# New instruction orders and a new table of selection steps in an eight-core audio tower

### What is the reference?

```python
h = tok(x)                               # two tanh layers, square, two tanh layers, conv of 15 taps, stride 2: 375 -> 188 tokens
h = h + attn0(layernorm(h))              # 32 heads of 2, causal, softmax
h = h + moe(layernorm(h))                # 16 experts, top 2, all experts computed, layernorm inside
h = h + attn1(layernorm(h))              # 8 heads of 8; for each row of 188 scores only the 56 largest count
h = h + ffn(layernorm(h))                # top 94 of 188 tokens by a router, 93 of them get the gelu block

# inside attn1
k_val = int(N * K_RATIO)                                  # 188 * 0.3 = 56
attn = jnp.einsum('bhnd,bhmd->bhnm', q, k) * scale
_, top_idx = jax.lax.top_k(attn, k_val)
mask = mask.at[bi, hi, ni, top_idx].set(0.0)              # minus infinity elsewhere
attn = jax.nn.softmax(attn + mask, axis=-1)
```

### What was edited?

The instructions of each engine stay the same; the four order lists and `FILLS` are replaced. On TensorE's list five tokens that stand for no instruction (`x:n.16`) are gone. Left out below are most lines of the lists of TensorE, ScalarE and GpSimd; VectorE's list is whole, and of the table the first three lines, all zeros in both, are left out.

```diff
 PE_ORDER = """
-x:1.16 x:0.16 x:4.16 x:3.16 x:2.16 tok:0.0 tok:0.1 tok:0.2 wc:0.0 tok:0.3 wc:0.1 tok:0.4 tok:0.5 tok:0.12 v0:0
...
-tok:3.12 a:2.0 tok:3.13 a:2.1 x:2.17 v1:0 a:2.2 a:2.3 val:0.2 moeT:2 a:2.4 val:0.3 a:2.5 a:2.6 val:0.4 a:2.7 val:0.5
-a:2.8 val:0.6 hn2T:2 a:2.9 qk1:2 val:0.7 a:2.10 a:2.11 val:0.8 a:2.12 val:0.9 a:2.13 val:0.10 a:2.14 a:2.15 val:0.11
...
-val:0.15 score:1.4 hn1T:3 rows:3.0 score:1.5 score:1.6 score:1.7 val:0.16 rows:3.1 y1T:0 rows:3.2 gate:3 yn1T:0
-rows:3.3 proj1:0 rows:3.4 rows:3.5 gT:3 rows:3.6 v1:1 x:3.0 x:3.1 rows:3.7 x:3.2 h3T:0 v0:3 route:0 ffz0:0 x:3.3
-x:3.4 x:3.5 ffz1:0 x:3.6 x:3.7 x:3.8 x:3.9 ffo:0 x:3.10 ffT:0 x:3.11 x:3.12 x:3.13 val:1.0 x:3.14 x:3.15 val:1.1
...
-val:2.13 val:2.14 spread:0 val:2.15 spread:1 val:2.16 y1T:2 yn1T:2 proj1:2 h3T:2 route:2 ffz0:2 ffz1:2 spread:2
-ffo:2 ffT:2 val:3.0 val:3.1 val:3.2 val:3.3 val:3.4 val:3.5 val:3.6 val:3.7 val:3.8 val:3.9 val:3.10 val:3.11
-val:3.12 val:3.13 val:3.14 val:3.15 val:3.16 y1T:3 yn1T:3 proj1:3 h3T:3 route:3 ffz0:3 ffz1:3 spread:3 ffo:3 ffT:3
+tok:0.0 tok:0.1 tok:0.2 wc:0.0 tok:0.3 tok:0.4 tok:0.5 tok:0.12 tok:0.13 tok:1.0 tok:1.1 v0:0 wc:0.1 tok:1.2 tok:1.3
...
+val:0.2 val:0.3 a:2.4 a:2.5 val:0.4 a:2.6 a:2.7 val:0.5 a:2.8 hn2T:2 a:2.9 val:0.6 qk1:2 val:0.7 a:2.10 val:0.8 a:2.11
+a:2.12 val:0.9 a:2.13 val:0.10 a:2.14 val:0.11 a:2.15 a:2.16 val:0.12 a:2.17 heads:1 y0T:3 yn0T:3 val:0.13 score:1.0
...
+y1T:0 score:1.5 rows:3.3 yn1T:0 score:1.6 gT:3 score:1.7 rows:3.4 proj1:0 x:3.0 rows:3.5 rows:3.6 h3T:0 x:3.1 rows:3.7
+x:3.2 v0:3 v1:1 x:3.3 x:3.4 x:3.5 route:0 x:3.6 x:3.7 x:3.8 ffz0:0 x:3.9 x:3.10 x:3.11 ffz1:0 x:3.12 ffo:0 ffT:0
+x:3.13 val:1.0 x:3.14 x:3.15 val:1.1 a:3.0 val:1.2 x:3.17 a:3.1 moeT:3 a:3.2 val:1.3 a:3.3 a:3.4 val:1.4 a:3.5 a:3.6
...
+val:2.15 score:3.5 val:2.16 y1T:2 yn1T:2 proj1:2 h3T:2 route:2 score:3.6 score:3.7 ffz0:2 ffz1:2 v1:3 ffo:2 ffT:2
+val:3.0 val:3.1 val:3.2 val:3.3 val:3.4 val:3.5 val:3.6 val:3.7 val:3.8 val:3.9 val:3.10 spread:0 val:3.11 spread:1
+val:3.12 spread:2 val:3.13 val:3.14 val:3.15 val:3.16 y1T:3 yn1T:3 proj1:3 h3T:3 route:3 ffz0:3 spread:3 ffz1:3 ffo:3
+ffT:3
...
 ACT_ORDER = """
...
-x:1.3 rows:1.6 x:1.4 x:1.5 rf:0 rows:1.7 x:1.6 x:1.7 tok:2.12 hn2T:0 x:1.8 x:1.9 v0:1 hs:0 x:1.10 rg:0 x:1.11
-tok:2.13 x:1.12 x:1.13 keys1:0.0 x:1.14 x:1.15 rb:2 a:1.0 keys1:0.1 moec:1 a:1.1 keys1:0.2 a:1.2 fheads:0 a:1.3 rd:1
-a:1.4 score:0.0 a:1.5 rf:1 a:1.6 a:1.7 exps:0.0 a:1.8 parts:2.0 a:1.9 hn2T:1 a:1.10 score:0.1 a:1.11 hs:1 exps:0.1
-rg:1 score:0.2 a:1.12 exps:0.2 score:0.3 keys1:1.0 a:1.13 keys1:1.1 a:1.14 keys1:1.2 exps:0.3 un:0.0 a:1.15 fheads:1
...
+rows:1.6 rf:0 x:1.6 x:1.7 rows:1.7 x:1.8 x:1.9 hn2T:0 v0:1 x:1.10 tok:2.12 x:1.11 x:1.12 hs:0 x:1.13 x:1.14 rg:0
+x:1.15 a:1.0 keys1:0.0 moec:1 tok:2.13 keys1:0.1 a:1.1 keys1:0.2 a:1.2 fheads:0 rd:1 a:1.3 rb:2 a:1.4 a:1.5 score:0.0
+rf:1 a:1.6 a:1.7 score:0.1 a:1.8 hn2T:1 a:1.9 exps:0.0 hs:1 a:1.10 rg:1 score:0.2 a:1.11 parts:2.0 keys1:1.0 a:1.12
+keys1:1.1 score:0.3 a:1.13 keys1:1.2 a:1.14 exps:0.1 fheads:1 a:1.15 score:0.4 y0T:2 score:0.5 parts:2.1 score:0.6
+exps:0.2 score:0.7 parts:2.2 rows:2.0 yn0T:2 exps:0.3 rows:2.1 rows:2.2 rows:2.3 rc:2 hn1T:2 un:0.0 rows:2.4 exps:0.4
...
 POOL_ORDER = """
...
-fgains:0 x:1.12 x:1.13 sq:2 x:1.14 x:1.15 frests:0.0 frests:0.1 keep:0 fgains:1 frests:1.0 frests:1.1 kept:0.0 f1:2
-f2:2 kept:0.1 h1b:2 kept:0.2 x:2.0 x:2.1 x:2.2 x:2.3 kept:0.3 x:2.4 x:2.5 x:2.6 x:2.7 x:2.8 x:2.9 kept:0.4 x:2.10
...
-x:4.0 x:4.1 x:4.2 x:4.3 x:4.4 x:4.5 x:4.6 x:4.7 kept:2.1 x:4.8 x:4.9 residual:1 keep:2 x:4.10 x:4.11 x:4.12 x:4.13 x:4.14
-x:4.15 kept:2.2 kept:2.3 kept:2.4 gains:3 rests:3.0 rests:3.1 kept:2.5 kept:2.6 kept:2.7 residual:2 keep:3 kept:3.0 kept:3.1
-kept:3.2 kept:3.3 kept:3.4 kept:3.5 kept:3.6
...
+x:1.12 x:1.13 x:1.14 x:1.15 fgains:0 frests:0.0 frests:0.1 sq:2 fgains:1 frests:1.0 frests:1.1 f1:2 f2:2 h1b:2 x:2.0
+x:2.1 x:2.2 x:2.3 x:2.4 kept:0.0 x:2.5 x:2.6 kept:0.1 x:2.7 kept:0.2 x:2.8 x:2.9 x:2.10 x:2.11 x:2.12 x:2.13 keep:0
...
+x:4.1 x:4.2 x:4.3 keep:2 x:4.4 x:4.5 x:4.6 x:4.7 x:4.8 kept:2.0 kept:2.1 x:4.9 x:4.10 x:4.11 x:4.12 x:4.13 residual:1
+x:4.14 x:4.15 kept:2.2 kept:2.3 kept:2.4 gains:3 order:0 rests:3.0 kept:2.5 rests:3.1 kept:2.6 kept:2.7 kept:3.0
+residual:2 kept:3.1 kept:3.2 kept:3.3 kept:3.4 kept:3.5 kept:3.6 keep:3
...
 DVE_ORDER = """
-nt:0 sc:0 lc:0.0 fk:0 lc:0.1 lc:0.2 frow:0.1 frow:0.3 frow:0.5 frow:0.7 nt:1 yn:0 sc:1 h1:0 lg:0 G:0 yn:1 h1:1 nt:2
-lg:1 G:1 mx:0 nh:0 fq:0 sc:2 mx:1 max:0.0 max:0.1 nh:1 max:0.2 fq:1 max:0.3 max:0.4 max:0.5 max:0.6 max:0.7 yn:2
-h1:2 lg:2 G:2 nt:3 sc:3 mx:2 nh:2 yn:3 max:1.0 h1:3 max:1.1 max:1.2 max:1.3 max:1.4 max:1.5 max:1.6 max:1.7 ba:0
-lg:3 G:3 bn:0 mx:3 nh:3 yn:4 h1:4 max:2.0 max:2.1 max:2.2 max:2.3 lg:4 max:2.4 G:4 max:2.5 max:2.6 max:2.7 ba:1 bn:1
-mx:4 nh:4 max:3.0 max:3.1 max:3.2 max:3.3 max:3.4 max:3.5 max:3.6 max:3.7 ba:2 bn:2 lk:0 ch:0.0 ch:0.1 ch:0.2 ch:0.3
-ch:0.4 ch:0.5 ch:0.6 ch:0.7 ch:0.8 ch:0.9 ch:0.10 ch:0.11 ch:1.0 ch:1.1 ch:1.2 ch:1.3 ch:1.4 ch:1.5 ch:1.6 ch:1.7
-ch:1.8 ch:1.9 ch:1.10 ch:1.11 ba:3 ch:2.0 ch:2.1 ch:2.2 ch:2.3 ch:2.4 ch:2.5 ch:2.6 ch:2.7 ch:2.8 ch:2.9 ch:2.10
-ch:2.11 bn:3 ch:3.0 ch:3.1 ch:3.2 ch:3.3 ch:3.4 ch:3.5 ch:3.6 ch:3.7 ch:3.8 ch:3.9 ch:3.10 ch:3.11 rest:0
+nt:0 sc:0 lc:0.0 fk:0 lc:0.1 lc:0.2 frow:0.1 frow:0.3 nt:1 frow:0.5 frow:0.7 yn:0 sc:1 h1:0 lg:0 G:0 yn:1 h1:1 nt:2
+lg:1 G:1 mx:0 nh:0 fq:0 mx:1 max:0.0 sc:2 nh:1 max:0.1 fq:1 max:0.2 max:0.3 max:0.4 max:0.5 max:0.6 yn:2 h1:2 max:0.7
+lg:2 G:2 nt:3 sc:3 mx:2 nh:2 yn:3 max:1.0 h1:3 lg:3 max:1.1 ba:0 max:1.2 max:1.3 G:3 max:1.4 max:1.5 max:1.6 max:1.7
+bn:0 mx:3 nh:3 yn:4 h1:4 max:2.0 max:2.1 max:2.2 max:2.3 lg:4 max:2.4 G:4 ba:1 bn:1 max:2.5 mx:4 max:2.6 nh:4 max:2.7
+max:3.0 max:3.1 max:3.2 max:3.3 ba:2 max:3.4 bn:2 max:3.5 max:3.6 max:3.7 lk:0 ch:0.0 ch:0.1 ch:0.2 ch:0.3 ch:0.4
+ch:0.5 ch:0.6 ch:0.7 ch:0.8 ch:0.9 ch:0.10 ch:0.11 ch:1.0 ch:1.1 ch:1.2 ch:1.3 ch:1.4 ba:3 ch:1.5 ch:1.6 ch:1.7 ch:1.8
+ch:1.9 bn:3 ch:1.10 ch:1.11 ch:2.0 ch:2.1 ch:2.2 ch:2.3 ch:2.4 ch:2.5 ch:2.6 ch:2.7 ch:2.8 ch:2.9 ch:2.10 ch:2.11
+ch:3.0 ch:3.1 ch:3.2 ch:3.3 ch:3.4 ch:3.5 ch:3.6 ch:3.7 ch:3.8 ch:3.9 ch:3.10 ch:3.11 rest:0
 """
 
...
 FILLS = [
...
-    0, 0, 20, 2, 6, 1, 1, 0, 0, 1, 1, 1, 1, 1, 1, 0, 26, 10, 4, 5, 1, 1, 14, 1, 1, 10, 1, 1, 11, 1, 1, 1, 1, 0, 1, 1,
-    0, 1, 1, 1, 1, 1, 1, 84, 1, 8, 1, 1, 31, 1, 1, 2, 1, 1, 1, 7, 1, 1, 1, 1, 1, 9, 1, 1, 18, 4, 0, 0, 0, 0, 0, 0, 0,
-    0, 7, 1, 1, 0, 0, 0, 6, 1, 14, 10, 9, 1, 5, 1, 1, 1, 1, 0, 1, 1, 0, 1, 1, 1, 1, 1, 1, 0, 1, 8, 1, 1, 117, 1, 1,
-    1, 17, 1, 1, 1, 1, 1, 9, 1, 1, 26, 8, 1, 1, 20, 1, 8, 1, 1, 14, 0, 0, 0, 0, 4, 1, 2, 1, 1, 1, 1, 0, 0, 1, 1, 0,
-    1, 1, 1, 1, 1, 1, 0, 1, 14, 40, 1, 19, 1, 9, 1, 1, 47, 1, 1, 1, 10, 1, 1, 1, 1, 1, 8, 1, 1, 27, 5, 1, 1, 60, 2,
-    10, 1, 1, 17, 1, 25, 25, 1, 9, 1, 8, 1, 1, 246
+    0, 0, 5, 5, 1, 1, 0, 0, 1, 1, 3, 3, 1, 1, 0, 0, 18, 3, 6, 10, 1, 12, 1, 1, 8, 1, 1, 0, 9, 1, 1, 1, 1, 0, 1, 1, 0,
+    1, 1, 1, 1, 1, 1, 85, 1, 14, 1, 1, 32, 1, 1, 0, 1, 1, 1, 6, 1, 1, 1, 1, 1, 9, 1, 1, 27, 5, 1, 1, 12, 0, 0, 0, 0,
+    0, 8, 1, 1, 24, 1, 1, 1, 1, 0, 0, 1, 0, 0, 0, 1, 1, 0, 1, 1, 1, 1, 1, 1, 0, 0, 0, 1, 3, 1, 9, 1, 1, 128, 1, 1, 1,
+    8, 1, 1, 1, 1, 1, 8, 1, 1, 21, 14, 1, 1, 31, 1, 11, 1, 1, 8, 1, 1, 0, 1, 16, 7, 19, 1, 1, 1, 1, 0, 2, 1, 1, 0, 1,
+    1, 1, 1, 1, 1, 0, 1, 23, 1, 8, 1, 1, 0, 100, 1, 1, 1, 6, 1, 1, 1, 1, 1, 8, 1, 1, 0, 20, 5, 1, 1, 0, 52, 17, 28, 1,
+    16, 1, 0, 7, 1, 8, 1, 1, 0, 15, 11, 225
 ]
```

More of the change, by code:

```diff
@@ L224 @@
-proj0:2 rows:2.5 rows:2.6 rows:2.7 val:0.0 val:0.1 v0:2 hn1T:2 gate:2 gT:2 x:2.0 x:2.1 tok:3.0 x:2.2 x:2.3 tok:3.1
-x:2.4 x:2.5 tok:3.2 x:2.6 x:2.7 tok:3.3 x:2.8 x:2.9 tok:3.4 x:2.10 x:2.11 tok:3.5 x:2.12 x:2.13 x:2.14 x:2.15
-tok:3.12 a:2.0 tok:3.13 a:2.1 x:2.17 v1:0 a:2.2 a:2.3 val:0.2 moeT:2 a:2.4 val:0.3 a:2.5 a:2.6 val:0.4 a:2.7 val:0.5
-a:2.8 val:0.6 hn2T:2 a:2.9 qk1:2 val:0.7 a:2.10 a:2.11 val:0.8 a:2.12 val:0.9 a:2.13 val:0.10 a:2.14 a:2.15 val:0.11
-a:2.16 val:0.12 a:2.17 heads:1 y0T:3 val:0.13 yn0T:3 score:1.0 val:0.14 score:1.1 proj0:3 score:1.2 score:1.3
@@ L229 @@
-val:0.15 score:1.4 hn1T:3 rows:3.0 score:1.5 score:1.6 score:1.7 val:0.16 rows:3.1 y1T:0 rows:3.2 gate:3 yn1T:0
-rows:3.3 proj1:0 rows:3.4 rows:3.5 gT:3 rows:3.6 v1:1 x:3.0 x:3.1 rows:3.7 x:3.2 h3T:0 v0:3 route:0 ffz0:0 x:3.3
-x:3.4 x:3.5 ffz1:0 x:3.6 x:3.7 x:3.8 x:3.9 ffo:0 x:3.10 ffT:0 x:3.11 x:3.12 x:3.13 val:1.0 x:3.14 x:3.15 val:1.1
-a:3.0 x:3.17 val:1.2 moeT:3 a:3.1 a:3.2 a:3.3 val:1.3 a:3.4 a:3.5 val:1.4 a:3.6 a:3.7 val:1.5 a:3.8 a:3.9 a:3.10
-hn2T:3 a:3.11 qk1:3 a:3.12 a:3.13 a:3.14 val:1.6 a:3.15 a:3.16 val:1.7 a:3.17 y0T:4 val:1.8 yn0T:4 val:1.9 proj0:4
@@ L234 @@
[L234 to L238, removed]
@@ L239 @@
-val:2.13 val:2.14 spread:0 val:2.15 spread:1 val:2.16 y1T:2 yn1T:2 proj1:2 h3T:2 route:2 ffz0:2 ffz1:2 spread:2
-ffo:2 ffT:2 val:3.0 val:3.1 val:3.2 val:3.3 val:3.4 val:3.5 val:3.6 val:3.7 val:3.8 val:3.9 val:3.10 val:3.11
```

(18 more changed lines are left out.)

72 lines of the change are left out of this document (38 added, 34 removed).

### What does the profiler show before the change?

How to read it: one execution, slowest core, us unless ns; L and a number is a source line. 1 busy time by engine, 2 the same in 40 slices (tenths; PEclk the granted TensorE clock), 3 DMA queues, 4 the chain that set the end, 5 groups by cost and what they waited for, 6 DMA issues and landing times.

```text
span 666.8 us, 14721 instructions; the slowest of 8 cores (661.4 to 666.8 us)
## 1 busy us (share of the span) xinstructions
PE 463.1 (69%) x3709; PEld 273.3 (41%) x3709; DVE 517.5 (78%) x2505; ACT 435.6 (65%) x1196; POOL 162.1 (24%) x196
## 2 busy tenths in 40 slices
PE   4569977998945889883698997497676475533235
...
DVE  5361223355999998818999999999999989999972
ACT  2356968789895688899779787976646833321221
...
PEclk9999969699555798995569997688755555555555
...
## 3 DMA queue, kind: packets, MB, share of 16 engines
...
## 4 chain that ended last, share of the span: by engine, by line
PE 27%; DVE 23%; issue 22%; ACT 21%; POOL 3%; DMA 2%; ACTq 1%; DVEq 1%; SPq 0%; POOLq 0%
DVE w_s L2020 9%; DVE m L2015 7%; ACT e_s L1415 3%; PE ps_s L757 2%; PE ps_vx L1071 2%; PE ps_s L874 2%; ACT w_s L1405 2%; DMA pack_attn<-in_attn 2%; PE ps_y L785 2%; ACT squared L1495 2%; PE ps_s L766 1%; ACT w_s L1427 1%; ACT pt L1435 1%; ACT w_s L1402 1%; PE ps_y L891 1%
## 5 line engine op out<-in xcount | busy, mean ns | idle before, releaser
L2020 DVE MATCH_REPLACE8 w_s<-m,w_s 128x188 f32<-128x188 f32 x672 | 220.6, 337 | 0.0
L2015 DVE MAX8 m<-w_s 128x8 f32<-128x188 f32 x576 | 169.0, 341 | 0.3 <-DVE hn L2048 0.3
L1602 POOL TENSOR_TENSOR e_s<-e_s,w_s 128x564 f32<-128x564 f32 x31 | 42.8, 1380 | 209.0 <-ACT w_s L1427 209.0
L1597 POOL TENSOR_TENSOR hp<-hrg 128x376 f32<-128x376 f32 (+1 forms) x80 | 64.7, 825 | 55.4 <-ACT hrg L1337 45.8
L874 PE MATMUL ps_s<-hn1T,pack_up 128*128 128x376 f32 (+1 forms) x160 | 64.6, 495 | 8.6 <-ACT hrg L1337 7.2
L1299 ACT ACTIVATE e<-ps_s 128x752 f32<-128x752 f32 x64 | 51.4, 803 | 11.8 <-PE ps_y L789 7.9
L1435 ACT COPY pt<-ps_u 128x380 f32<-128x380 f32 x64 | 30.1, 471 | 41.5 <-PE ps_u L1059 41.1
L1057 PE MATMUL ps_u<-pack_tok,e_s 128*128 128x128 f32 x64 | 24.0, 375 | 47.7 <-POOL e_s L1602 29.3
L2020 DVE MATCH_VALUE_LOAD w_s<-m,w_s 128x8 f32 x672 | 52.6, 78 | 3.2 <-ACT e_s L1415 3.0
L1071 PE MATMUL ps_vx<-pt,vp 128*32 128x188 f32 (+2 forms) x384 | 38.7, 357 | 22.6 <-ACT pt L1435 22.6
L1335 ACT ACTIVATE hrg<-ps_s,pack_down 128x376 f32<-128x376 f32 (+1 forms) x80 | 41.8, 522 | 19.2 <-PE ps_s L875 18.6
(11 more groups left out here) (375 smaller groups left out, 1002.8 us busy)
## 6 DMA issues: line engine op xcount, KB each, us to landing
...
hsum<-in_rows SPq DMA_DIRECT2D x1, 2.5 KB
```

The source lines that it names most:

```text
L1597: pool.tensor_tensor(hp[:, e % RING, c], hr[:, e % RING, c], hg[:, e % RING, c], ALU.mult).then_inc(*pool_f.step(f"hp{e}"))
L1602: pool.tensor_tensor(e_s[:, k], e_s[:, k], w_s[:, k], ALU.subtract).then_inc(*pool_t.step(f"kept{k}"))
L2015: dve.max(m8[:, k, t, :], w_s[:, k, t, :]).then_inc(*dve_t.step(f"k{k}r{r}m{t}"))
L2020: dve.match_replace(w_s[:, k, t, :], m8[:, k, t, :], w_s[:, k, t, :], NEG)\
```

### How fast was the old version?

| | us |
|---|---|
| median of 3 timed runs (lowest to highest) | 666.94 (666.52 to 667.11) |
| span of the profiled execution, slowest core (fastest core) | 666.8 (661.4) |
| VectorE (DVE) busy | 517.5 (78%) |
| TensorE (PE) busy | 463.1 (69%) |
| ScalarE (ACT) busy | 435.6 (65%) |
| GpSimd (POOL) busy | 162.1 (24%) |

### Faster or slower?

Change in run time: +0.96%.

| | before | after |
|---|---|---|
| median of the timed runs, us (lowest to highest) | 666.99 (666.52 to 667.11), 4 runs | 672.59 (671.68 to 675.27), 4 runs |
| ratio to before, 95% interval | | 1.0096 (1.0074 to 1.0118) |
| span of the profiled execution, us: slowest core (fastest) | 666.8 (661.4) | 673.7 (662.2), timed 675.27 |
| DVE / PE / ACT busy on that core, us | 517.5 / 463.1 / 435.6 | 515.4 / 475.4 / 432.6 |

What follows compares the result with a forecast made beforehand. The prediction took VectorE's selection steps to bound the kernel from about 160 us on. It summed 666.9 - 7 - 2 - 3 = about 655 us, put the likeliest time at 657.0 us as such orders seldom come out whole, range 646 to 669.

Steps and rivals of the forecast that it cites:

- VectorE's idle time behind 160 us: Selection stretch, 161 to 630 us: no instruction is removed, so only idle time there and the 37 us tail can shrink.
- The wait of 12.8 us for unit 3's attention output: VectorE at `yn:3`: about 30 fewer early steps and 14 kept for behind it give back about 7 of 12.8 us.
- the neighbouring waits: VectorE's 3.1 us wait for pair 1's scores and pair 2's start: about 2 us more given back together.
- The tail: Behind the last selection step: two stages put ahead of most choice work, less about 1 us for `spread:3`; net 3 us gained.
- 4.2 were forecast: Tail: VectorE takes the transposed output and the projection sooner, ahead of most choice work; 2.2 + 2.0 us gained.
- Laying out the router values of pair 3 ahead of half of the last block's matmuls: Tail: `spread:3` ahead of `ffz1:3` may cost the last block about 1 us.
- The way to the other side that I named: Pair 0's exponentials, later on ScalarE, starve VectorE early: end near 672 us; chance of slower by over 0.2% was 0.18.
- The part that was priced: VectorE's waits from about 160 us on and the tail: gains of 7, 2 and 3 us.

### Why was the prediction wrong?

**The step that failed.** The prediction said that only VectorE's idle time behind 160 us and the tail behind the last step could shrink, and it left the first 160 us out of the sum, though the diff relays the lists of TensorE and ScalarE there too. The main cause of the measured slowdown lies in that stretch: the new order from about 95 to 157 us, the experts of the first two units and the start of the third unit's attention. With that stretch alone put back to the order of before, the new kernel took 659.06 us in place of 672.59, 13.5 us less, and 1.3% less than the kernel before (ratio to it 0.9872, 0.9846 to 0.9898, in place of 1.0096, which makes the stretch worth about 15 us). The first selection step then starts at 153.8 to 157.8 us over the cores; in the new kernel it is at 163.5 to 171.3, and before it was 158.1 to 161.4. The selection is one long serial stretch of about 460 us on VectorE, so what delays its start delays the end: from first to last step it takes 461.4 us in the new kernel and 460.0 with that stretch put back (means of the cores), and nearly all of the gain is the earlier start.

**How that stretch costs.** The numbers here are means of the cores, of the new kernel against the one with that stretch put back. Experts of the first unit: 24.5 us in place of 19.8. Two things come together there. TensorE waits 2.0 to 2.7 us on every core for a transpose that comes too early in its new list, and it runs at half of its clock (granted clock 0.50, the level of 1.2 GHz) for 14.5 us in place of 3.4. On the two cores of the new kernel with only 3.4 us of half clock the experts still take about 3 us longer, so I estimate 3 us of the difference for the order itself and the rest for the clock. Attention of the third unit: 38.6 us in place of 32.3, with 20.8 us at half clock in place of 6.8. By 0.29 us for each us at half clock, worked out from 24 cores below, the clock is about 4 of these 6 us, again an estimate. Putting back the experts' order alone gave 667.71 us and repaired the experts but not the attention (39.2 us); putting back the attention's start alone gave a ratio of 1.0051 (1.0018 to 1.0085) and repaired neither, with the last selection step at 627.3 us against 627.5 (means of the cores).

What sets off the half clock in the attention is read from the traces and was not tested alone: in the new kernel and in both of these partial ones TensorE waits for ScalarE once for 1.6 to 3.1 us early in the attention, and the clock falls beside that wait, at 142.7 to 149.1 us on 23 of 24 cores. With the whole stretch put back the first wait of that length, 1.9 us, comes some 15 us later, and so does the fall (158.6 to 161.2 us). That TensorE's clock is gated by how busy it has been, with two levels, is what the Trainium skill says (TensorE: Matmul & The Clock Gate, Part 1: The HAM clock gate); the trace agrees in that TensorE was busy 3.29 of 5 us in the window in which the clock fell from 1.00 to 0.50.

**The wait of 12.8 us for unit 3's attention output.** I said that VectorE has used up all 312 selection steps of pair 0 when it comes to this output, that the new table issues about 30 fewer early and keeps 14 for behind it, and that 7 us of the wait come back, with 2 more from the neighbouring waits. The wait fell to 10.4 us (12.0 on one core), and from first to last selection step the kernel gained 5.2 us (means: 466.6 to 461.4) in place of 9; with the first 157 us put back it gained 6.6 (460.0). The direction was right, the size nearly twice too large, and the mechanism was only half there. The new table does issue 28 steps fewer early (94 in place of 122 ahead of the third unit's router), but all 312 are again used up when VectorE comes to the wait: none is kept. Of the mean idle time between first and last step 2.3 us went at this wait and 7.6 us at the waits for scores and for other units' outputs, and a new wait of 3.1 us, for ScalarE's squares of the queries and keys of attention 1, came in. Even with the order of 95 to 157 us put back, where all starts about 10 us sooner, the wait is 10.3 to 12.0 us. What holds the output back was not tested.

**The tail.** I expected 3 us less; it became 1.8 us longer on every core (38.8 or 38.9 us against 37.1). What I had counted came about: from the transposed output of the last pair's attention to the sum behind it (`h3`) 7.4 us became 3.6, so 3.8 were gained where 4.2 were forecast. What I had not looked at undid it: ScalarE's new list has the last-round exponentials of chunks 5 and 6 ahead of the copies that TensorE waits for, TensorE stood still for 19.1 us while the selection ran, and its leftover work, with three router spreads in it, put the transposed output 5.1 us later. With three tokens of ScalarE's list alone put back behind those copies the tail was 33.7 or 33.8 us and the ratio to before 1.0002; with the three router spreads alone moved ahead of the pile it was 34.9 or 35.0 us, so the loss needs both. The Trainium skill says of the queues of ScalarE, VectorE and GpSimd that they are "strict FIFO" (PSUM — Partial Sum Buffer, Engine vs sequencer instructions); the trace agrees, with a copy that was ready at 606.4 us and ran at 624.9. Laying out the router values of pair 3 ahead of half of the last block's matmuls was forecast to cost about 1 us. The last choice starts 12.0 us behind the start of `h3` in place of 13.3 (1.3 gained), but its sum waits 1.9 us for the last block's output, so choice and output take 6.2 us in place of 4.5 (1.7 lost): 0.4 us in all.

**The way to the other side that I named**, pair 0's exponentials coming late for the selection with an end near 672 us, names about the measured time, but by luck: the loss has another cause. The kernel that took 659.06 us keeps these exponentials and the table as in the new kernel behind 157 us; its VectorE waits 7.0 us for such exponentials over the whole run on its slowest core, and it is still faster than before.

**Without that stretch the change is a gain, but not from where I had placed it.** With the order of 95 to 157 us as before it gains 9 us against the kernel before in the same runs (659.06 against 667.96). About 7 us of that come from the first 95 us, which the prediction had not priced either: the new order starts the first experts at 91.9 us in place of 98.8 (means). The part that was priced, all behind 157 us with the tail, gave little by itself: with the first 157 us as before the kernel took 665.22 us, a ratio of 0.9971. The 6.6 us that the way from first to last step gained there were mostly taken back by a first step 3.1 us later and the tail's 1.8 us.
